# A nine-product graph kernel on one core: row sums of 20 groups moved from VectorE to ScalarE with extra loads, 15 more blocks split, and a plan counted in nanoseconds

**Profiler page.** The page is one execution under the profiler, slowest core; times in us unless marked ns, Lnnn a source line. Parts: engine busy times, 40 slices in busy tenths (PEclk is TensorE's granted clock), DMA queues, the critical chain, the costliest instruction groups (busy, mean ns, idle before and its releaser), DMA issues.

```text
span 1761.3 us, 19540 instructions
## 1 busy us (share of the span) xinstructions
PE 1747.4 (99%) x7800; PEld 1406.2 (80%) x7800; DVE 1226.6 (70%) x1267; ACT 933.9 (53%) x1184; POOL 0.2 (0%) x4
## 2 busy tenths in 40 slices
PE   9999999999999999999999999999999999999998
PEld 5467788888888888888888888888888888888886
DVE  5998989876575446555475547554588666889986
ACT  0223355645465445645465546554556445667775
POOL 0000000000000000000000000000000000000000
PEclk9999999999999999999999999999999999999999
DMA  9865556545575457465565657364666567999994
GB/s 376 349 240 194 199 226 253 193 166 193 199 279 213 167 201 263 160 235 210 193 242 191 230 199 288 144 239 167 241 237 218 212 239 295 381 374 343 381 383 158
DMA packets 64651, 425.83 MB, mean 242 GB/s; under 512 B 6832, under 2 KB 11056, under 8 KB 13744
## 3 DMA queue, kind: packets, MB, share of 16 engines
q1 hardware_dynamic: 60336, 422.48, 63.5%
q10 hardware_dynamic: 4224, 2.10, 0.4%
HBM read 422.45 MB, written 2.10 MB: 241 GB/s over the span
## 4 chain that ended last, share of the span: by engine, by line
PE 96%; DMA 1%; SPq 1%; DVE 1%; ACT 0%; issue 0%; DVEq 0%; ACTq 0%
PE ps_main L1001 18%; PE ps_main L1003 18%; PE ps_main L1002 18%; PE ps_part L1001 9%; PE ps_part L1003 9%; PE ps_part L1002 9%; PE ps_main L1007 5%; PE ps_rows L1017 4%; DMA land<-in_at 1%; PE ps_h L1012 1%; PE ps_h L1011 1%; PE ps_h L1013 1%; PE ps_h L1001 0%; PE ps_h L1002 0%; PE ps_h L1003 0%; PE ps_h L1049 0%
## 5 line engine op out<-in xcount | busy, mean ns | idle before, releaser
L991 DVE TENSOR_TENSOR pool<-land,pool 128x2048 fp32r<-128x2048 f32 x362 | 822.9, 2288 | 315.7 <-ACT pool L683 273.1
L683 ACT CAST pool<-land 128x2048 fp32r<-128x2048 f32 x298 | 568.8, 1912 | 344.9 <-PE ps_part L1003 182.0
L1001 PE MATMUL ps_main<-pool,x_hi 128*128 128x512 f32 x1416 | 558.6, 394 | 0.0
L1003 PE MATMUL ps_main<-pool,x_lo 128*128 128x512 f32 x1416 | 551.7, 390 | 0.0
L1002 PE MATMUL ps_main<-pool,x_hi 128*128 128x512 f32 x1416 | 551.3, 389 | 0.0
L1003 PEld LDWEIGHTS ps_main<-pool,x_lo 128*128 128x128 f32 x1416 | 265.7, 188 | 56.2
L1001 PEld LDWEIGHTS ps_main<-pool,x_hi 128*128 128x128 f32 x1416 | 266.0, 188 | 55.8 <-issue 1.4
L1002 PEld LDWEIGHTS ps_main<-pool,x_hi 128*128 128x128 f32 x1416 | 266.0, 188 | 55.5 <-issue 1.7
L1001 PE MATMUL ps_part<-pool,x_hi 128*128 128x512 f32 x712 | 282.8, 397 | 0.7 <-DVE x_lo L932 0.7
L1003 PE MATMUL ps_part<-pool,x_lo 128*128 128x512 f32 x712 | 277.5, 390 | 0.0
L1002 PE MATMUL ps_part<-pool,x_hi 128*128 128x512 f32 x712 | 277.2, 389 | 0.0
(11 more groups left out here) (111 smaller groups left out, 890.1 us busy)
## 6 DMA issues: line engine op xcount, KB each, us to landing
land<-in_at SPq DMA_DIRECT2D x333, 1024.0 KB, 4.9
land<-in_a SPq DMA_DIRECT2D x64, 1024.0 KB, 6.5
x_res<-in_x SPq DMA_DIRECT2D x8, 256.0 KB, 11.2
out<-h ACTq DMA_DIRECT2D x8, 256.0 KB, 6.2
land<-in_at SPq DMA_DIRECT2D x4, 256.0 KB, 5.2
agg<-in_xt SPq DMA_DIRECT2D x4, 256.0 KB, 9.2
h<-in_xt SPq DMA_DIRECT2D x4, 256.0 KB, 10.6
later_t<-in_later SPq DMA_DIRECT2D x1, 771.0 KB, 21.0
```

The lines of the kernel that those rows point to most:

```text
L683: nc.scalar.copy(pool[:, HI[v], :], loaded(v)).then_inc(act_groups, 1)
L991: nc.vector.tensor_tensor(pool[:, RAW[v], :], loaded(v), pool[:, HI[v], :].bitcast(F32), ALU.subtract).then_inc(lo_done, 1)
L1001: nc.tensor.matmul(bank[:, :], tile(hi, jt), block_hi, start=t.first and j == 0, stop=False)
L1003: return nc.tensor.matmul(bank[:, :], tile(lo, jt), block_hi, start=False, stop=t.final and j == GJ - 1)
```

**Timings so far.**

| what | value |
|---|---|
| time, median of 3 runs | 1764.45 us (1762.92 to 1764.89) |
| time of the profiled execution | 1763.1 us |
| its span | 1761.3 us |
| TensorE (PE) busy | 1747.4 us, 99% |
| VectorE (DVE) busy | 1226.6 us, 70% |
| ScalarE (ACT) busy | 933.9 us, 53% |
| HBM traffic | 425.83 MB, mean 242 GB/s |
| chain that ended last | PE 96%, DMA 1% |

**Reference program.**

```python
A1 = a * A;  A1[i, i] += 1 - a                      # layer 0, product 0
d  = A1.sum(axis=1)                                 # row sums of A
x  = LN(x + relu((A1 @ x / d) @ W.T + b))
x  = LN(x + x @ W_self + (A @ x / clip(A.sum(1), 1)) @ W_neigh)   # product 1
u, v = x, ...
for _ in range(3):                                  # products 2 to 6; the last u isn't needed
    v = mlp_uv(A @ u);  u = mlp_vu(A @ v)           # three 128x128 layers, leaky relu
x  = LN(x + v)
x  = LN(x + (A / rowsum) @ x @ W_in + (A.T / colsum) @ x @ W_out) # products 7 and 8
```

**Patch.** In rows 3 to 7 of product 0 all groups are split (before: only those with g < row), and they are taken in the order 0 to 7. VectorE adds up only groups 0 to 3 of these rows. For groups 4 to 7 the sum comes from 20 new loads (5 rows x 4), which fetch the other layout of A with rows on the partitions; ScalarE runs one activation with `accum_out` over each, into `sum_part`, and `degree` adds it with one more instruction. The new loads stand in the queue after every second visit of a row. The plan counts in ns with new costs, in steps of 25; the ScalarE casts of unshared groups have no column sum. The blank matmuls ahead of the first product go from 32 to 14. Some small loads change place.

```diff
-SLACK = 10
+SLACK = 2300
 BANKS = 3
-BLANKS = 32
+BLANKS = 14
+FULL = 3
+HALF = NG // 2
...
     if p == 0:
-        return [(row, g, g < row) for row in range(NCH) for g in list(range(row, NG)) + list(range(row))]
+        return [(row, g, g < row) for row in range(NCH)
+                for g in (range(NG) if row >= FULL else [*range(row, NG), *range(row)])]
...
-    return [Visit(v, p, row, g, p > 0 or g < row, shared)
+    return [Visit(v, p, row, g, p > 0 or g < row or row >= FULL, shared)
...
+SUMS = [(row, j) for row in range(FULL, NCH) for j in range(GJ)]
+ADDED = [w.v for w in VISITS if w.p == 0 and (w.row < FULL or w.g < HALF)]
+SEQ = []
+for _w in VISITS:
+    SEQ.append(_w.v)
+    if _w.p == 0 and _w.row >= FULL and _w.g % 2 == 0:
+        SEQ.append(SUM_ID[_w.row, _w.g // 2])
...
-    LOAD, LATENCY, SYNC, HI, LO, ACC = 13, 9, 1, 9, 10, 10
+    STEP = 25
+    LOAD, LATENCY, SYNC, PE_LATENCY = 2540, 2000, 60, 190
+    HI, HI_SUM, LO, ACC, SUM, SMALL = 1920, 3250, 2300, 2300, 2110, 700
+    SPLIT_HALF, WHOLE_HALF = 1362, 1716
...
+                if v >= NV:
+                    row, j = SUMS[v - NV]
+                    rows = a_blocks[HALF:, row][:, :, j * CH:(j + 1) * CH].rearrange("g p f -> p g f")
+                    sp.dma_start(land[:, RAW[v], :].rearrange("p (g f) -> p g f", f=CH), rows).then_inc(raw_in[RAW[v]], 16)
+                    continue
...
-                if vis.p < 2:
+                if summed(vis):
...
+                elif what == "sum":
+                    v = which[0]
+                    wait_landed(act, v)
+                    nc.scalar.activation(loaded(v), loaded(v), ACT.Copy,
+                                         accum_out=sum_part[:, v - NV:v - NV + 1]).then_inc(sums_done, 1)
...
+                    if row >= FULL:
+                        k = GJ * (row - FULL)
+                        dve.wait_ge(sums_done, k + GJ)
+                        nc.vector.tensor_tensor(own, whole, sum_part[:, k:k + GJ], ALU.add).then_inc(deg_step, 1)
```

More of the change, by code:

```diff
@@ L93 @@
 NV = len(VISITS)
-CHAIN = {
[L97 to L112, removed]
@@ new lines @@
+SUMS = [(row, j) for row in range(FULL, NCH) for j in range(GJ)]
+SUM_ID = {rj: NV + k for k, rj in enumerate(SUMS)}
+ADDED = [w.v for w in VISITS if w.p == 0 and (w.row < FULL or w.g < HALF)]
+ADDED_IN = [[v for v in ADDED if VISITS[v].row == row] for row in range(NCH)]
+SEQ = []
[3 more added lines that the diff above has]
+        SEQ.append(SUM_ID[_w.row, _w.g // 2])
+PLACE = {v: i for i, v in enumerate(SEQ)}
+CHAIN = {
+    DIFF: [("DVE", "mix", 750), ("PE", "rows", 890), ("DVE", "sums", 3250), ("ACT", "std", 300), ("DVE", "norm", 1350),
+           ("ACT", "hi", 620), ("DVE", "lo", 690)],
+    MEAN: [("DVE", "agg", 690), ("PE", "rows", 890), ("DVE", "sums", 3250), ("ACT", "std", 300), ("DVE", "norm", 1350),
+           ("ACT", "hi", 620), ("DVE", "lo", 690)],
+    MLP_IN: [("DVE", "agg", 690), ("PE", "lin1", 860), ("ACT", "act1", 1420), ("DVE", "low1", 690), ("PE", "lin2", 690),
+             ("ACT", "act2", 1420), ("DVE", "low2", 690), ("PE", "lin3", 690), ("ACT", "act3", 710), ("PE", "rows", 890),
+             ("ACT", "hi", 620), ("DVE", "lo", 690)],
+    MLP: [("DVE", "agg", 690), ("ACT", "act1", 1420), ("DVE", "low1", 690), ("PE", "lin2", 690),
+          ("ACT", "act2", 1420), ("DVE", "low2", 690), ("PE", "lin3", 690), ("ACT", "act3", 710), ("PE", "rows", 890),
+          ("ACT", "hi", 620), ("DVE", "lo", 690)],
+    MLP_NORM: [("DVE", "agg", 690), ("ACT", "act1", 1420), ("DVE", "low1", 690), ("PE", "lin2", 690), ("ACT", "act2", 710),
+               ("PE", "rows", 890), ("DVE", "sums", 3700), ("ACT", "std", 300), ("DVE", "norm", 1350), ("ACT", "hi", 620),
+               ("DVE", "lo", 690)],
+    INMSG: [("DVE", "agg", 690), ("PE", "rows", 890), ("DVE", "sums", 1200)],
+    OUTMSG: [("ACT", "agg", 620), ("PE", "rows", 890), ("DVE", "sums", 2600), ("ACT", "std", 300), ("DVE", "scale", 400),
+             ("ACT", "norm", 1650), ("ACT", "store", 100)],
@@ L113 @@
 }
 SIDE = {
-    DIFF: ([("DVE", "fold", 9), ("PE", "deg", 2), ("DVE", "degree", 5)], "sums"),
-    MEAN: ([("PE", "turn", 2), ("ACT", "turned", 4), ("PE", "own", 4)], "sums"),
+    DIFF: ([("DVE", "fold", 2000), ("PE", "deg", 950), ("DVE", "degree", 1200)], "sums"),
+    MEAN: ([("PE", "turn", 450), ("ACT", "turned", 620), ("PE", "own", 890)], "sums"),
 }
@@ L120, with summed @@
 ORDER = {pr: e for e, pr in enumerate(CHUNKS)}
+def summed(w):
+    return w.p == 0 and w.shared or w.p == 1
 class Plan:
-    LOAD, LATENCY, SYNC, HI, LO, ACC = 13, 9, 1, 9, 10, 10
+    STEP = 25
+    LOAD, LATENCY, SYNC, PE_LATENCY = 2540, 2000, 60, 190
+    HI, HI_SUM, LO, ACC, SUM, SMALL = 1920, 3250, 2300, 2300, 2110, 700
+    SPLIT_HALF, WHOLE_HALF = 1362, 1716
     def __init__(self):
@@ L155, in ready @@
     def ready(self, key, late=0):
-        return self.at.get(key, 1 << 30) + self.SYNC + late <= self.t
+        return self.at.get(key, 1 << 40) + self.SYNC + late <= self.t
     def put(self, engine, cost, entry, key):
         self.order[engine].append(entry)
-        self.free[engine] = self.t + cost
-        self.at[key] = self.t + cost
+        end = self.free[engine] = max(self.free[engine], self.t - self.STEP) + cost
+        self.at[key] = end + (self.PE_LATENCY if engine == "PE" else 0)
     def known(self, q, g, split):
@@ L181, in load @@
     def load(self):
-        while self.loads < NV:
-            v = self.loads
+        while self.loads < len(SEQ):
+            v = SEQ[self.loads]
             free = self.open_buffers()
-            if len(free) < SPARE or v - AHEAD >= 0 and not self.ready(("raw", v - AHEAD)):
+            if len(free) < SPARE or self.loads >= AHEAD and not self.ready(("raw", SEQ[self.loads - AHEAD])):
                 return
@@ L188, in load @@
             self.holder[free[0]] = v
-            self.load_end = max(self.t + self.LATENCY, self.load_end) + self.LOAD
+            more = self.LOAD // 4 if v < NG or v < NCH * NG and v % NG == 3 else 0
+            self.load_end = max(self.t + self.LATENCY, self.load_end) + self.LOAD + more
             self.at["landed", v] = self.load_end
@@ L228, in side_ready @@
         if p == 0:
-            if i == 0 and not self.ready(("acc", NG * row + NG - 1)):
+            if i == 0 and not self.ready(("acc", ADDED_IN[row][-1])):
+                return False
+            if i == 2 and row >= FULL and not self.ready(("sum", SUM_ID[row, GJ - 1])):
                 return False
@@ L264, in chain_ready @@
             return False
-        if p == 0 and name == "norm" and row < NCH - 1 and not self.ready(("x0", row)):
+        if p == 0 and name == "norm" and not self.ready(("x0", row)):
             return False
@@ L304, in pick_turn @@
             for w in waiting:
-                if w.v >= self.loads:
+                if ("landed", w.v) not in self.at:
                     break
@@ L329, in pe @@
             u = len(self.turns) - 1
-            self.put("PE", 6 if w.split else 8, ("half", u, 0), ("half", u))
+            self.put("PE", self.SPLIT_HALF if w.split else self.WHOLE_HALF, ("half", u, 0), ("half", u))
             self.half = u
@@ L335, in pe @@
         w = VISITS[turn.v]
-        self.put("PE", 6 if w.split else 8, ("half", u, 1), ("turn", u))
+        self.put("PE", self.SPLIT_HALF if w.split else self.WHOLE_HALF, ("half", u, 1), ("turn", u))
         end = self.free["PE"]
@@ L343, in pe @@
         if w.split and (turn.part or not w.shared):
-            self.at["gone", w.v] = end + 1
+            self.at["gone", w.v] = end + self.PE_LATENCY
         if turn.final:
             if turn.part:
-                self.at[turn.q, turn.row, "parts"] = end + 1
+                self.at[turn.q, turn.row, "parts"] = end + self.PE_LATENCY
                 self.spills.append((turn.q, turn.row))
             else:
-                self.at[turn.q, turn.row, "end"] = end + 1
+                self.at[turn.q, turn.row, "end"] = end + self.PE_LATENCY
                 self.ended += 1
@@ L362, in act @@
             self.spills.pop(0)
-            self.put("ACT", 4, ("spill", *pr), (*pr, "spill"))
+            self.put("ACT", self.SMALL, ("spill", *pr), (*pr, "spill"))
             self.part_open.remove(pr)
@@ L366, in act @@
         n = self.x0_count
-        if n < NCH - 1 and self.ended >= n:
-            self.put("ACT", 4, ("x0", n), ("x0_hi", n))
+        if n < NCH and self.ready(("landed", n)):
+            self.put("ACT", self.SMALL, ("x0", n), ("x0_hi", n))
             self.x0_count += 1
@@ L371, in act @@
         n = self.mix_count
-        if n < NCH and self.ended >= n and (not n or self.ready((0, n - 1, "mix"))) and self.t > 40:
-            self.put("ACT", 4, ("mix_in", n), ("mix_in", n))
+        if n < NCH and (not n or self.ready((0, n - 1, "mix"))) and self.ready(("landed", NG * n + 5 if n else NG)):
+            self.put("ACT", self.SMALL, ("mix_in", n), ("mix_in", n))
             self.mix_count += 1
```

(102 more changed lines are left out.)

**Predicted.** TensorE was taken to bound the kernel, busy 50.00 of 50 us in rows 3 to 7. Split groups -12, start -4 and new stalls +3 summed to -13 us, giving 1751 us, range 1744 to 1760.

**Outcome.** Change in run time: +1.2%.

The changed kernel takes 1785.4 us (median of 4 runs, 1782.5 to 1786.6) where the kernel before takes 1764.4 us: a ratio of 1.0118, interval 1.0101 to 1.0136, 21 us slower. Its profiled execution took 1782.5 us, with a span of 1780.7 us.

What follows compares the result with a forecast made beforehand.

Steps and rivals of the forecast that it cites:

- Whole groups into split ones: TensorE, rows 3 to 7: 15 of 36 whole groups become split, gaining 0.71 to 0.89 us each, 11 to 13 us in all.
- The price of a sum load: DMA queue: 20 loads of 1 MB at 263 GB/s and a share of 0.70, about 2.7 us each, some 54 us.
- The DMA share: DMA engines while the sum loads are spread over roughly 180 us: busy share rises from 0.50 to 0.70 to about 0.85 to 0.95.
- New stalls of 3 us: TensorE: more split groups hold two buffers each, so 3 us of new stalls were allowed.
- 4 us at the start: Before the first product: 18 fewer blank matmuls save 5.2 us, less what the first landing holds back; counted as 4 us.
- The way to a slower end: Rows 3 to 7: queued sum loads take buffers, blocks land late, TensorE starves 20 to 25 us; about 1772 us, slower at 0.07.

**Why the prediction was wrong, and which terms held.**

The kernel was forecast at 1751 us and took 1785.4 us, 21 us slower than before. **The main cause is the 20 new sum loads, and the larger part of their cost goes when the four runs that each partition fetches no longer lie exactly 8 MB apart in HBM.** With those loads and their sums left out, the rest of the change kept and the plan made anew for it, the kernel took 1754.1 us. So the loads cost 31.3 us: TensorE was idle for 23.9 us between 100 and 300 us, and ran at a granted clock of 0.96 there, up to 8 us more. With the same loads read from a copy with a step of 8 MB + 4 KB it took 1768.3 us, 17.1 us less. With each partition's data in one run of 8 KB it took 1764.0 us. No copy was read at a step of exactly 8 MB, so it isn't shown that a separate copy alone changes nothing.

- **Whole groups into split ones: nearly right.** The forecast took 11 to 13 us for 15 groups. With the split rows and no sum loads the kernel took 1754.1 us, and 1764.7 us with neither, only the new plan and 14 blanks: 10.5 us. The split groups starved nobody; without the sum loads TensorE was busy for 199.97 of 200 us.
- **The price of a sum load: the step that failed.** The forecast priced it like any 1 MB load, about 2.7 us of all 16 DMA engines, from a window that held only ordinary loads. By the load queue's share of the engines' time, 68.0% of 1780.7 us with the sum loads and 64.3% of 1751.3 us without, a sum load held them for 4.2 us. When only the step was padded it was 2.8 us, with 8 KB runs 2.6 us: the forecast's price, which would have been right for another layout. In the changed kernel's half-microsecond slices the rate fell from about 400 to 220 to 300 GB/s with the engines busy throughout. The Trainium skill, DMA: Bandwidth & Descriptors, section "Latency and other measured facts", tells of copies between HBM tensors that slow down when the partitions' rows lie 4 or 8 MiB apart, and that at 4 MiB run at full rate again with 4 KiB of padding. The padded run agrees, with 17.1 us, though here the step lies between the runs of one partition. The page calls its mechanism an inference, and no run here shows one.
- **The DMA share came out as forecast, by luck.** 0.85 to 0.95 was forecast, and it was 0.89 between 60 and 340 us. But it was made of dearer loads and fewer other bytes: 299 GB/s, where the kernel with 8 KB runs moved 307 GB/s at a share of 0.80.
- **New stalls of 3 us: mis-sized.** They were 24 us. In the stall around 130 us a late sum load held ScalarE, the instruction on VectorE that adds the sum to the row degrees waited 6.18 us for it, the next low part stood behind that, and TensorE ran dry for 5.88 us. Two more stalls, of 6.09 and 5.30 us, came without that wait: there ScalarE had waited for a sum load, and for an ordinary one. With the loads well laid out the forecast was still missed: even cut to a quarter of their bytes, at a DMA share of 0.66, they left the kernel at 1763.7 us, against 1754.1 us without them. These 9.6 us aren't a matter of bytes, nor of late sum loads, for which ScalarE never waited there between 100 and 300 us. What is left is the buffers, the places in the queue, ScalarE's time and the order that the sums take; they were not told apart.
- **The clock was left out.** After each of the three long stalls the next matmuls started 0.42 or 0.43 us apart in place of 0.23, the 1.2 GHz level. Here a starved TensorE paid for the wait and again after it.
- **4 us at the start: not kept.** The forecast took 10.28 us, the length of the blanks, for their end, and so had 9.23 us of blanks and a gap of 0.88 us. The blanks lasted 10.28 us, and the product followed at once. That changes little: 18 of 32 blanks are 5.8 us by the right length, 5.2 us by the forecast's, and the first product starts 5.2 us earlier. It waits 2.35 us of that for loads. With the plan and blanks alone TensorE then waited 5.5 us more between 500 and 1600 us, and the kernel took 1764.7 us, no difference.
- **The way to a slower end was named** (sum loads in the one queue, late blocks, TensorE starved for 20 to 25 us, about 1772 us), but at a chance of 0.07 and without asking how these loads read HBM. The starving came to 23.9 us; the 1772 us still counted on the start's 4 us and left out the clock.

In the forecast's terms: -10.5 us for the split groups in place of -12, nothing for plan and blanks in place of -4, and +31.3 us for the sum loads in place of +3. Each is a difference between two runs of one chain, so that they add up to the 21 us is no further proof. Of the 31.3 us, 17.1 went with the padded step, 4.6 more with 8 KB runs and a quarter of the bytes, and 9.6 only with the loads and sums themselves. A plan that counts a sum load at 4600 ns in place of 2540 took 1803.8 us, so correcting that cost alone doesn't give the loss back.

**What to carry to other kernels.**

Price a new load by its own pattern in HBM: the diff showed runs that lay 8 MB apart. A share of busy DMA engines doesn't show the error; here it came out as forecast with loads that cost 4.2 us in place of 2.7. When a copy in another layout cures a load, it has changed run length and step together, so pad the step alone before blaming the runs, and read a copy with the old step too, which was left out here. And where a helper's result is needed in the middle of an in-order engine's list, ask what stands behind that wait: around 130 us VectorE stood 6.18 us before an instruction of 0.16 us, and TensorE paid for it with 5.88 us and then with the lower clock.

**What the runs showed of the hardware that was not expected.**

- 4 KB added to a step of 8 MB between 2 KB runs, in a copy of the data, cut the DMA engines' time for a 1 MB load from 4.2 to 2.8 us, and the kernel by 17.1 us. Runs of 2 KB as such cost little: laid end to end they took 2.7 us a load and the kernel 1766.5 us, 8 KB runs 2.6 us and 1764.0 us.
- After idle spells of 5.30 to 6.09 us TensorE's granted clock was at its lower level: matmuls started 0.42 or 0.43 us apart in place of 0.23. Between 120 and 140 us it averaged 0.85.
